# The second gate's diagonal made on ScalarE instead of VectorE, in a fused adaLN block on eight cores

### Which function is being tuned?

```python
x = L0_attn_x                                     # (8, 512, 512)
mod = (_silu(c) @ wmod).reshape(8, 6, 1, -1)
sa, ca, ga, sb, cb, gb = (mod[:, i] for i in range(6))
ga = (2 * (ga >= 0) - 1) * jnp.maximum(jnp.abs(ga), 0.25)
gb = (2 * (gb >= 0) - 1) * jnp.maximum(jnp.abs(gb), 0.25)
h = _layernorm(x) * (1 + ca) + sa
x = x + ga * attention(h)                         # 8 heads of 64, with the projection Wo
h = _layernorm(x) * (1 + cb) + sb
x = x + gb * feed_forward(h)                      # silu(gate) * up, down; int weights with scales
```

### Which lines change?

The four products that make the second gate's diagonal leave VectorE's queue, where they stood between `group_look(0)` and the last head's `join_halves`. In their place ScalarE makes four scaled copies of the identity, in its queue behind the last head's `lower_half` and ahead of the last `result_hi`. The waits are the same two. The first gate's diagonal stays where it was.

```diff
@@ ScalarE
             lower_half(H - 1)
+
+            act.wait_ge(gate_step, 12)
+            act.wait_ge(gate_mm, 1)
+            for f in range(KT):
+                d = act.activation(gate_diag[:, f * P:(f + 1) * P], ident[:, :], ACT.Copy,
+                                   scale=gate_col[:, 1, f:f + 1])
+            d.then_inc(diag_done, 1)
             result_hi(PAIRS - 1)
@@ VectorE
-            def diagonal(g):
-                dve.wait_ge(gate_step, 12 if g else 5)
-                if g:
-
-                    dve.wait_ge(gate_mm, 1)
+            def first_diagonal():
+                dve.wait_ge(gate_step, 5)
                 for f in range(KT):
                     d = dve.tensor_scalar(gate_diag[:, f * P:(f + 1) * P], ident[:, :],
-                                          gate_col[:, g, f:f + 1], None, ALU.mult)
+                                          gate_col[:, 0, f:f + 1], None, ALU.mult)
                 d.then_inc(diag_done, 1)
...
                 if h == 0:
-                    diagonal(0)
+                    first_diagonal()
...
             group_look(0)
-            diagonal(1)
             join_halves(H - 1)
```

### What did one profiled run look like?

How to read it: one execution, slowest core, us unless ns; L and a number is a source line. 1 busy time by engine, 2 the same in 40 slices (tenths; PEclk the granted TensorE clock), 3 DMA queues, 4 the chain that set the end, 5 groups by cost and what they waited for, 6 DMA issues and landing times.

```text
span 203.3 us, 2784 instructions; the slowest of 8 cores (198.6 to 203.3 us)
## 1 busy us (share of the span) xinstructions
PE 183.7 (90%) x994; PEld 152.4 (75%) x994; DVE 141.2 (69%) x250; ACT 119.7 (59%) x222; POOL 85.3 (42%) x84
## 2 busy tenths in 40 slices
PE   6939879999999999898999959999999999999960
PEld 6929768888888788485577747789998788889930
DVE  3588698869789957699797885878635454436660
ACT  3000869872269598999997826666576655423210
POOL 5159614396053988488697951221100000000160
PEclk9975999999999999999999996999999999999997
DMA  5999999240685669789993000000000000000023
GB/s 88 291 330 317 330 317 302 98 106 2 151 190 175 156 165 297 232 172 325 303 325 148 0 3 0 3 0 0 3 0 2 0 3 0 0 0 3 0 106 110
DMA packets 10898, 25.68 MB, mean 126 GB/s; under 512 B 1280, under 2 KB 1280, under 8 KB 10880
## 3 DMA queue, kind: packets, MB, share of 16 engines
q1 hardware_dynamic: 10880, 25.45, 43.3%
HBM read 20.47 MB, written 1.05 MB: 106 GB/s over the span
## 4 chain that ended last, share of the span: by engine, by line
PE 52%; DVE 18%; ACT 14%; issue 5%; DMA 4%; POOL 3%; SPq 1%; POOLq 1%; DVEq 0%; ACTq 0%
PE banks L513 10%; PE banks L814 10%; PE banks L589 5%; PE banks L563 5%; DMA wmod_stage<-wmod 4%; ACT square_out L961 3%; PE banks L549 3%; PE banks L835 2%; PE banks L550 2%; ACT pr L923 2%; PE banks L841 2%; ACT w_ff L968 2%; DVE gate_diag L1283 2%; PE banks L572 2%; DVE g L1469 2%
## 5 line engine op out<-in xcount | busy, mean ns | idle before, releaser
L1545 POOL TENSOR_TENSOR pr<-pr,rinv 128x512 f32<-128x512 f32 x30 | 32.0, 1092 | 19.6 <-DVE rinv L1213 19.3
L814 PE MATMUL banks<-h_lo,w_ff 128*128 128x256 f32 (+1 forms) x136 | 26.2, 315 | 0.4 <-DVE h_lo L1419 0.4
L814 PE MATMUL banks<-h_hi,w_ff 128*128 128x256 f32 (+1 forms) x136 | 26.2, 315 | 0.1
L1655 POOL TENSOR_TENSOR xr<-xr,t 128x512 f32<-128x512 f32 x3 | 3.8, 1286 | 51.5 <-DVE t L1456 51.5
L923 ACT ACTIVATE pr<-banks,negmax 128x512 f32<-128x512 f32 x32 | 22.0, 695 | 3.4 <-DVE negmax L1208 3.2
L1217 DVE TENSOR_TENSOR pt_lo<-banks,pt_hi 128x512 fp32r<-128x512 f32 x32 | 20.9, 682 | 4.3 <-ACT pt_hi L929 4.3
L814 PEld LDWEIGHTS banks<-h_hi,w_ff 128*128 128x128 f32 x136 | 21.1, 190 | 2.9 <-issue 0.5
L814 PEld LDWEIGHTS banks<-h_lo,w_ff 128*128 128x128 f32 x136 | 20.7, 190 | 2.2 <-DVE h_lo L1419 0.6
L929 ACT ACTIVATE pt_hi<-banks 128x512 fp32r<-128x512 f32 x32 | 18.7, 607 | 5.0 <-PE banks L563 5.0
L1466 DVE SCALAR_TENSOR_TENSOR a_sb<-tanh_sb,banks 128x256 f32<-128x256 f32 (+1 forms) x17 | 8.5, 499 | 18.0 <-ACT tanh_sb L1083 17.6
L563 PEld LDWEIGHTS banks<-ident,pr 128*128 128x128 f32 x128 | 14.3, 140 | 7.0 <-DVE pt_lo L1217 5.1
(11 more groups left out here) (152 smaller groups left out, 408.1 us busy)
## 6 DMA issues: line engine op xcount, KB each, us to landing
w_raw<-w_ffn SPq DMA_DIRECT2D x11, 768.0 KB, 10.7
wmod_stage<-wmod SPq DMA_DIRECT2D x4, 1024.0 KB, 15.5
wmod_stage<-wmod SPq DMA_DIRECT2D x4, 512.0 KB, 8.9
kt<-k_hi SPq DMA_DIRECT2D x12, 128.0 KB, 2.3
xr<-x SPq DMA_DIRECT2D x4, 256.0 KB, 4.9
wq_stage<-w_q SPq DMA_DIRECT2D x2, 512.0 KB, 11.8
wk_stage<-w_k SPq DMA_DIRECT2D x2, 512.0 KB, 14.2
wv_stage<-w_v SPq DMA_DIRECT2D x2, 512.0 KB, 13.4
```

Source lines behind the costliest of these rows:

```text
L814: mm = pe.matmul(bank, lhs, (h2_lo if part == 1 else h2_hi)[:, k, t0:t1], start=(n == 0), stop=(n == KT * parts - 1))
L1545: pool.tensor_tensor(row_, row_, rinv[:, h % 2, st:st + 1].to_broadcast([P, S]), ALU.mult)\
```

### How long did it take before?

| what | value |
|---|---|
| time, median of 3 executions | 206.73 us (206.35 to 217.15) |
| the profiled execution's own time | 205.16 us |
| its span on the slowest core, core 5 | 203.3 us |
| spans of cores 0 to 7 | 198.6, 200.2, 201.3, 199.1, 199.2, 203.3, 200.3, 202.2 us |
| granted TensorE clock, mean, cores 0 to 7 | 0.968, 0.976, 0.985, 0.963, 0.984, 0.967, 0.969, 0.973 |
| busy on core 5: PE, DVE, ACT, POOL | 183.7, 141.2, 119.7, 85.3 us |

### What happened to the run time?

Faster: a run takes 1.2% less time than it did.

| | before | with the change |
|---|---|---|
| median of 4 executions | 206.55 us (206.35 to 217.15) | 203.90 us (203.53 to 204.29) |
| ratio of the times | | 0.9881, 95% interval 0.9839 to 0.9923 |
| profiled execution: its time, longest span | 205.16 us, 203.3 us | 204.29 us, 202.5 us |

The change makes the kernel 1.2% faster: 2.65 us by the medians, 2.5 us when the highest execution before is set aside. The two profiled executions alone differ by only 0.9 us, and their longest spans by 0.8 us.

A forecast was written before the change was run, and what follows sets the result against it. Bound: the ScalarE-VectorE chain from the last c to a_lo, holding TensorE on core 5. Resuming 2.1 us sooner plus 1.5 us of clock gains core 5 some 3.6 us; the slowest span falls 2.7 us, giving 204.0 us, range 202.6 to 206.6.

The forecast's parts named there:

- The time: forecast 204.0 us, a fall of 2.7 us: Whole kernel: the slowest core's span falls from 203.3 to about 200.6 us; predicted time 204.0 us, range 202.6 to 206.6.
- The 4.21 us on core 5: VectorE's four diagonal products before the last join take 4.21 us on core 5, 0.85 on core 6; removing them saves that.
- Four ScalarE copies at 0.24 us each: ScalarE between c and a_hi: four 128x128 copies, 0.95 us in all, beside the 0.74 us join; about 0.2 us added delay.
- TensorE resumes 2.1 us sooner on core 5: Output projection on core 5: a_lo ends near 120.1, so TensorE, idle 2.44 us before, resumes about 2.1 us sooner.
- Without the idle time the clock stays up, 1.5 us: TensorE on core 5, the 3.2 us after the idle time: granted clock 0.54 no longer drops, returning 1.5 us.
- The end is then set by a core that never had the stretch: Kernel end: with core 5 at about 199.7 us, a core such as core 6 at 200.3 plus 0.2 us is slowest.
- The strongest other side: Collision moves into a_lo or join on some core, copies near 0.4 us each, a_hi later everywhere: 207.6 us; slower given 0.03.

### Why the prediction held, and which of its terms were off

The main cause of the measured gain is that VectorE's four diagonal products no longer stand ahead of the last head's join, where on three of eight cores three of the four products each waited for a whole GpSimd instruction. That made 4.2 us of work that takes 0.85 us, and TensorE sat idle for 2.4 us on those cores. With nothing changed but GpSimd waiting until the products were done, they took 0.85 us on all cores and the time fell from 206.51 to 203.81 us. With unused products put back on VectorE beside the change, four cores had the 4.2 us again and the time was 206.56 us.

The steps below use one interval, "from c to the first result": from the start of ScalarE's last copy c to the first addition of a feed-forward result to x.

- **The time: forecast 204.0 us, a fall of 2.7 us; measured 203.9 us, a fall of 2.65 us.** The direction and the cause were right. That the sum is this close is luck in good part. It was taken from the spans of one profiled execution, 205.16 us, which was shorter than the other executions before (206.35 to 206.73 us). The longest span, which was to fall by 2.7 us, fell by 0.8 us from that profiled execution to the one with the change.
- **The 4.21 us on core 5 are a collision with GpSimd that falls on some cores only.** Right. The three long products lasted 1.51, 1.35 and 1.32 us beside GpSimd instructions of 1.55, 1.30 and 1.29 us, and with GpSimd idle none was long on any core. The Trainium skill, "SBUF — State Buffer", section "Who interferes with whom", says that VectorE and GpSimd share a pair of ports as an exclusive lock, that VectorE takes it in its two-port modes and with two inputs in SBUF, and that the order of issue decides who is blocked. The trace agrees that one side is blocked: on core 6, where the products took 0.27 us each, GpSimd's conversion took 2.12 us instead of 1.55. It does not show that the order of issue decides: on both cores the second product is recorded 0.12 us behind the start of the conversion.
- **Four ScalarE copies at 0.24 us each, 0.95 us in all, delay a_hi by 0.2 us.** The copies were mis-sized: each takes 0.39 to 0.40 us, and the four, overlapping, 1.27 us. The price had come from two copies of twice the width that took 0.72 us together; each of those takes 0.41 us and they overlap, so half the width did not mean half the time. The delay of a_hi came out nearly right all the same: on cores without the long wait a_hi began 1.65 us after c instead of 1.39, 0.26 us more. The Trainium skill, "ScalarE: Activation LUTs", section "What ACT_TABLE_LOAD costs", gives a fixed part, one for a pointer operand and one per column; an estimate from it for 128 columns with a pointer scale is 186 + 93 + 0.833 x 128 = 386 ns. The trace is near it, 392 to 395 ns on core 5.
- **TensorE resumes 2.1 us sooner on core 5.** It was 1.74 us: TensorE resumed 5.82 us after c began and now does so 4.08 us after. The forecast gives no length for a_lo; its end of a_lo at 120.1 us leaves about 1.5 us for it behind the copies and a_hi, and it takes 1.72 us. a_lo took 0.69 us on core 5 before, 1.34 to 1.36 us on the five cores without the long wait, and 1.69 to 1.72 us now everywhere, beside GpSimd's bias additions. The rest of the gap is a_hi, which began about 0.1 us later than forecast.
- **Without the idle time the clock stays up, 1.5 us.** Right in kind: the 3.2 us after TensorE goes on now have a granted clock of 1.00 instead of 0.54. Two cores with the same wait of 2.4 us kept the full clock and needed 74.90 and 74.92 us from c to the first result against 76.21 us on core 5, so the drop was worth 1.3 us, and it fell on one core in that trace. Together core 5 gained 3.0 us, not 3.6.
- **The end is then set by a core that never had the stretch, such as core 6 with 0.2 us more, at 200.6 us.** This step missed twice. The cores without the long wait became 0.6 us slower, not 0.2 us, since a_lo began 0.25 us later and also took 0.36 us longer. And the longest span of the profiled execution was 202.5 us. All eight cores needed the same 73.14 to 73.19 us from c to the first result, but core 2 began its last c at 118.21 us (the others from 116.58 to 117.45), and its span ended 5.4 us after GpSimd's last addition (the others 3.2 to 5.2). The spans of one execution had been taken as fixed, while starts and last stores differ from one to the next.
- **The strongest other side, 207.6 us if the collision moved into a_lo or the join and the copies took 0.4 us.** Both conditions came true: the copies took 0.4 us and a_lo collided. But the copies run beside the join and a_lo waits only for the rest of one addition, so both together cost 0.6 us on a core without the long wait. The 207.6 us had no sum behind them.

### What carries over to other kernels?

When one core of eight needs 4 us for what another does in 0.9, look at what the neighbouring engine runs, not at the instruction: this collision came out one way or the other on cores whose starts differed by hundredths of a microsecond, on three of eight cores in one trace and on four, mostly others, in the next. The time is that of the slowest of eight cores, so three or four such cores are enough to set it. Take either party away, whichever is cheaper; here one wait on GpSimd, which later sat idle for over 49 us, did as much as moving the work to another engine. And judge such a change on all cores by an interval inside the program, here from c to the first result, which was the same within 0.1 us where the spans differed by 3.7 us.

### What did the runs show of the hardware that was not expected?

- Ahead of the join the four products had two outcomes and nothing between. In the two traces with products there and GpSimd running (16 cores), they took 4.19 to 4.31 us on seven and 0.85 or 0.86 us on nine. Behind a_lo, where only the first product waits for the end of an addition, they took 1.90 to 1.92 us on all eight cores.
- An idle wait of 2.4 us of TensorE was followed by the lower of its two clock levels (1.2 instead of 2.4 GHz, granted clock 0.50) on five of the seven cores that had it, and on none of those that waited up to 0.7 us. Windows from 122.5 to 126.5 us with the products put back, core 1 first, then core 0; columns are the window, then PE busy (x), PEclk, DMA share, GB/s:

```profile
122.50:126.50 4.00, 3.60 (x9) 0.57 0.01 2
```

```profile
122.50:126.50 4.00, 3.65 (x16) 1.00 0.00 0
```

- Nine matmuls against sixteen in the same four microseconds: after the idle time the work costs nearly double for a while, so that a wait of 2.4 us cost 3.4 to 3.7 us from c to the first result (75.96 to 76.26 us against 72.55 to 72.59), and 2.3 to 2.4 us on the two cores that kept the full clock (74.90 and 74.92 us).
- In all six traces the cores whose last c began latest, at 118.21 to 118.97 us, are the eleven that had the lower clock level a second time about 27 us into the run: from 26.9 to 30.9 us their granted clock was 0.57 to 0.63, on the other 37 cores 1.00, and there the last c began by 118.16 us at the latest. Why the clock fell there is not shown.
- The span ends 3.1 to 5.8 us after GpSimd's last addition, in every kernel here, with and without the change. It moves the longest span by as much as the whole change does, and I did not look for its cause.
